# Perceiver layer on 8 cores: feed-forward weight transposes moved to the tail, attention keys masked for four heads, new instruction orders

## Chip, cores and metric

One Trainium2 chip, 8 cores. Each core computes 8 of the 64 sequences with its own copy of the program and of all weights; the cores don't talk to each other. The metric is the time on the device in microseconds of the slowest core.

## What is computed

Per sequence: 32 queries of 256 channels, a context of 257 rows of 192 channels.

```python
x = x + xattn(layernorm(x), ctx)     # layernorm again with gamma, beta; 16 heads of 64; keys and values from ctx;
                                     # softmax over the 257 context rows; out @ Wo + bo
x = x + attn(layernorm(x))           # layernorm again; qkv = xn @ W_qkv + b_qkv; 16 heads of 16; softmax over 32; @ W_proj + b_proj
x = x + ffn(layernorm(x))            # token shift: xr, xk mix x and the token before, with mu_r, mu_k
                                     # sigmoid(xr @ Wr.T) * (relu(xk @ Wk.T)**2 @ Wv.T)
```

## The kernel before

The kernel is written in engine programs with semaphores by hand. Four lists of steps (PE_ORDER, ACT_ORDER, DVE_ORDER, POOL_ORDER, lines 69 to 94) give the order in which each engine does its part of each step; an engine is strictly in order. A step's name is followed by the sequence (`S2:4`) or by the half of the tokens (`PT0.1`; a half is four sequences, 128 tokens). SyncE (SP) issues nearly all DMAs in one fixed order.

*Start.* XT0/XT1 transpose the normed inputs of the two halves. D0/D1 and G0/G1 are the queries of the first and second token half, each 16 matmuls (L455) into one bank, copied by ACT (L789); D1 and G1 share the bank probT. J0, J1, J2 transpose the key weights (DVE and ACT copy them, L994, L818), CN makes DVE's constants, among them `headm` and those from the mask. H0 to H2 (first half) and I0 to I2 (second) multiply queries with key weights, so that scores can be taken against the raw context (L497, L504); ACT makes their rounded upper parts (H0 to H5, I0 to I5 on ACT, L797) and DVE the lower parts (L1003). The scores of a sequence wait for these.

*Loop over eight sequences j.* CT:j transposes the context (PE L515, ACT L823, DVE L1028), CU/CL split it into upper and lower parts (ACT L828, DVE L1034 and L1035, which signals `c_lower`). S0 to S3 are the scores of four heads each (PE L535), masked on DVE (L1043), exponentials on ACT (L835), reciprocals R on DVE, normalised by GpSimd (N0, N1, L372). P0, P1 transpose the probabilities (PE L546, ACT copies L841), U and L split them (ACT L849, GpSimd L382). AC weighs the context with them (L560 to L566; ACT L854, L856, DVE L1053), LP takes the last context row's. F0, F1, F2 transpose the feed-forward weights Wr, Wk, Wv (PE L595, four transposes each into the bank `post`); ACT copies Wr and Wv with one instruction each (L907), Wk with four that also scale it (L912). They are loaded early into tiles that are used only in the tail (x1, hn, hT). The context rows come through four slots, cx_in; a slot is loaded again when `c_lower` of its former sequence is there.

*Tail, for the two halves (.0 and .1), interleaved.* OM, OT0, OT1: value weights; WO: output projection; B0 to B3: layer norm on DVE (GpSimd takes the power, RB); T0, T1: transposes; QT, KT0, KT1: queries and keys of the self-attention (L662); VR: its values (L671), copied by ACT in four pieces (L877). For each half, DVE writes every 128 key channels once per head and masks them with `headm` (L1078, 128 partitions by 8 heads by 128 tokens), so that one matmul per sequence gives the scores of eight heads (SC0, SC1, L677, into one bank each). DVE subtracts the maximum (L1084, L1086), ACT takes the exponential E0, E1 (L893), PT0 and PT1 transpose (L684), PV weighs (L690), T4, PJ project, C0 to C3 and T3 norm and transpose, FK, FR, FV are the feed-forward matmuls, YO the last sum. Z steps are matmuls without use on PE (L717), which the program puts where PE would wait; O are the same at the start.

Each bank of PSUM has a chain of users: a step on PE waits until the step that had the bank before has been copied out (`same_bank_before`). Lines in the time rows are lines of this kernel.

Of the kernel before, what the change touches and what calls it, by code (L numbers as in the profile page):

```python
# [1224 lines left out]
```

## Time and profile before

| | us |
|---|---|
| median of 3 runs (lowest, highest) | 130.33 (127.61, 130.74) |
| the profiled execution | 128.83 |
| its span, slowest core (cores: 124.3 to 127.0) | 127.0 |
| busy: PE, DVE, ACT, POOL | 118.7, 81.8, 83.8, 51.7 |
| granted TensorE clock | 1.0 on all cores but one (0.999) |

The profiled execution is one run of the program on the chip, read on its slowest core; its span goes from that core's first instruction to its last, and the device's time is 1.83 us more. In the rows, PE is TensorE, PEld its weight loads, DVE VectorE, ACT ScalarE, POOL GpSimd, SPq SyncE's DMA queue. A matmul on 4-byte floats shows as two instructions. A row of a time line gives the start in us from the span's start, the length, the engine, the line, the operation with the tiles it writes and reads and how many instructions stand in the row; square brackets hold the engine's idle time before it and what ended that. Lengths of matmuls overlap, since they are pipelined: the distance from one start to the next says more. By the chain of work that ended last, PE holds 60% of the span, ACT 9%, DMA 8%, DVE 6%, POOL 5%.

### The profile page before, as it was taken

To read this page: it belongs to the slowest core of one execution; us is meant where nothing else is said; L and a number is where in the kernel's file an instruction comes from. 1 tells how busy PE (TensorE), PEld (TensorE's weight loads), DVE (VectorE), ACT (ScalarE), POOL (GpSimd) and SP (SyncE) were. 2 spreads that over 40 slices of the span, in tenths; PEclk is the share of its full clock that TensorE was granted. 3 is DMA by queue.
4 is the path that set the end of the run, shared out by engine and by line. 5 is a ranking of instruction groups with operands and counts; after the bars stand their busy time and mean duration, and the time that the engine had idled before them with its cause. 6 is when DMAs were issued, how large, how long until landed. Compare 5 with 4: busy or idle time off the path is not lost.

```text
span 127.0 us, 3139 instructions; the slowest of 8 cores (124.3 to 127.0 us)
## 1 busy us (share of the span) xinstructions
PE 118.7 (93%) x1146; PEld 103.2 (81%) x1146; DVE 81.8 (64%) x232; ACT 83.8 (66%) x222; POOL 51.7 (41%) x98
## 2 busy tenths in 40 slices
...
DMA packets 9538, 9.19 MB, mean 72 GB/s; under 512 B 2938, under 2 KB 8116, under 8 KB 9524
## 3 DMA queue, kind: packets, MB, share of 16 engines
...
q8 instruction: 9, 0.15, 0.5%
...
HBM read 8.70 MB, written 0.26 MB: 71 GB/s over the span
## 4 chain that ended last, share of the span: by engine, by line
PE 60%; ACT 9%; DMA 8%; DVE 6%; POOL 5%; SPq 5%; issue 3%; ACTq 0%; DVEq 0%
PE score L535 9%; DMA acm<-in_L_xattn_Wkv 8%; PE probT L546 4%; ACT pr L835 4%; PE score L606 3%; PE ac_tail L646 3%; PE probT L455 3%; PE post L646 3%; POOL pr L372 3%; PE probT L717 2%; PE ac_main L565 2%; POOL prT_l L382 2%; PE ac_tail L566 2%; SPq L309 2%; PE ac_main L560 2%
## 5 line engine op out<-in xcount | busy, mean ns | idle before, releaser
L372 POOL TENSOR_SCALAR pr<-pr,rsum,poison 128x257 f32<-128x257 f32 x32 | 18.1, 575 | 15.9 <-DVE rsum L1049 15.9
L382 POOL TENSOR_TENSOR prT_l<-prT,prT_h 128x512 fp32r<-128x512 f32 x16 | 20.8, 1301 | 4.4 <-ACT prT_h L849 4.3
L1043 DVE CUSTOM_DVE_ANT_0 sm<-score,mbias 128x257 f32<-128x257 f32 x32 | 13.3, 420 | 10.0 <-ACT pr L835 6.8
L835 ACT ACTIVATE pr<-sm,nmx 128x257 f32<-128x257 f32 x32 | 16.1, 506 | 0.2 <-DVE nmx L1043 0.2
L398 POOL TENSOR_TENSOR lw<-lw,minus_half 128x1 f32<-128x1 f32 x6 | 3.4, 559 | 28.1 <-DVE lw L979 28.0
L535 PE MATMUL score<-cT_h,qk_h 128*128 128x258 f32 x32 | 11.0, 343 | 0.0
L849 ACT ACTIVATE prT_h<-prT 128x512 fp32r<-128x512 f32 x16 | 9.9, 628 | 0.6 <-PE ac_tail L566 0.5
L841 ACT ACTIVATE prT<-probT 128x512 f32<-128x512 f32 x16 | 9.5, 597 | 1.1 <-PE probT L546 0.9
L546 PE MATMUL probT<-ident,pr 128*128 128x128 f32 x64 | 9.8, 275 | 0.0
L535 PE MATMUL score<-cT_h,qk_t 128*128 128x258 f32 x32 | 9.1, 284 | 0.0
L535 PE MATMUL score<-cT_l,qk_h 128*128 128x258 f32 x32 | 9.1, 283 | 0.0
L535 PE MATMUL score<-cT_h,qk_l 128*128 128x258 f32 x32 | 9.1, 283 | 0.0
L535 PE MATMUL score<-cT_l,qk_t 128*128 128x258 f32 x32 | 9.0, 283 | 0.0
L854 ACT ACTIVATE acm<-ac_main 128x512 f32<-128x512 f32 x8 | 4.8, 598 | 5.2 <-PE ac_tail L566 5.2
L365 POOL CAST cT_h<-left_h 128x2 fp32r<-128x2 f32 x8 | 1.5, 186 | 16.3 <-DVE left_l L1008 14.2
L546 PEld LDWEIGHTS probT<-ident,pr 128*128 128x128 f32 x64 | 7.3, 141 | 0.8 <-issue 0.4
L717 PE MATMUL score<-ident 128*128 128x128 f32 x32 | 6.4, 377 | 1.5 <-POOL ident L402 1.5
L1053 DVE TENSOR_TENSOR act_<-ac_tail,act_low 64x512 f32<-64x512 f32 x8 | 5.5, 682 | 2.9 <-ACT act_low L856 2.9
L717 PEld LDWEIGHTS score<-ident 128*128 128x128 f32 x32 | 6.0, 288 | 1.5 <-POOL ident L402 1.5
L560 PE MATMUL ac_main<-prT_h,c_hl 128*128 128x512 f32 x16 | 6.9, 430 | 0.0
L535 PEld LDWEIGHTS score<-cT_h,qk_h 128*128 128x128 f32 x32 | 6.0, 188 | 1.0 <-issue 0.3
L565 PE MATMUL ac_main<-prT_l,c_hl 128*128 128x512 f32 x16 | 6.4, 398 | 0.3 <-POOL prT_l L382 0.3
...
## 6 DMA issues: line engine op xcount, KB each, us to landing
...
```

What stands on the lines that cost most here:

```text
L372: last = pool.tensor_scalar(p, p, rsum[:, j % 2, t:t + 1], poison[:, 0:1], ALU.mult, ALU.mult)
L382: pool.tensor_tensor(prT_l[:, :, cut], prT[:, :, cut], prT_h[:, :, cut], ALU.subtract).then_inc(prob_lower, 1)
L535: last = pe.matmul(score[t % 2][:, 0:NK + 1], q[:, j, tile], c, start=(i == 0), stop=(i == len(products) - 1))
L546: last = pe.transpose(probT[:, m * 256 + i * P:m * 256 + (i + 1) * P], pr[j % 2][:, 2 * half + i, m * P:(m + 1) * P], ident[:])
L560: pe.matmul(ac_main[:], c[:, m, UPPER], prT_h[:, m, :], start=(m == 0), stop=False)
L565: pe.matmul(ac_main[:], c[:, m, UPPER], prT_l[:, m, :], start=False, stop=(m == 1))
L646: last = pe.matmul(bank[:, 0:DM], qT[:, k, part], wo[:, k, :], start=(k == 0), stop=(k == NPAIR - 1))
L717: pe.matmul(bank[:, 0:P], ident[:], ident[:], start=True, stop=True)
L835: act.activation(pr[j % 2][:, t, :], sm[:, t % 2, :], ACT.Exp, bias=nmx[:, j % 2, t:t + 1], scale=-1.0, accum_out=ssum[:, j % 2, t:t + 1]) ...
L841: act.activation(prT[:, :, half * 256:(half + 1) * 256], probT[:].rearrange("p (m c) -> p m c", m=2), ACT.Copy).then_inc(probT_copied, 1)
L849: act.activation(prT_h[:, :, cut], prT[:, :, cut], ACT.Copy).then_inc(prob_upper, 1)
L1043: dve.tensor_tensor_reduce(sm[:, t % 2, :], score[t % 2][:, 0:NK], mbias[:], DH ** -0.5, BIG, ALU.add, ALU.min, nmx[:, j % 2, t:t + 1]).th ...
```

## The change

1. F0, F1, F2 move out of the loop. PE does F0 behind the last loop step, F1 and F2 behind SC1.0; they write the bank probT instead of `post`. ACT copies F0 behind QT.0, F1 behind VR.0, F2 behind T4.0. The weights are loaded later, into the first three context slots, each as soon as its last context has been split (SP waits for `c_lower` 5, 6, 7). FR, FK and FV wait for the copies; a Z step also waits for the copies so far.
2. The keys are masked for four heads instead of eight: a key chunk of 128 channels is split in two halves of 64 rows, and each scores step does one matmul per sequence and half, into both score banks. So DVE can start on the first bank only after SC1. The heads come in another order, which the loads of the value bias and of the projection weights make good; these are cut in two DMAs each.
3. All four orders are new. In the start G1 follows D1 directly and DVE makes its constants first; in the tail VR.0 precedes SC0.0, one Z step stands where seven stood, and some other steps change places.

The diff, without the orders' middle parts for DVE and GpSimd and without declarations:

```diff
 PE_ORDER = (
-    "VA XT0 O O O O XT1 D0 J0 G0 J2 O LF CT:0 H0 J1 D1 CT:1 H1 H2 S0:0 I0 S1:0 G1 CT:2 S2:0 S3:0 I1 S0:1 P0:0 S1:1 CT:3 "
-    "P1:0 S2:1 S3:1 I2 S0:2 S1:2 P0:1 S2:2 AC:0 S3:2 P1:1 CT:4 S0:3 VB S1:3 LV P0:2 AC:1 S2:3 S3:3 P1:2 S0:4 F0 CT:5 S1:4 "
-    "S2:4 P0:3 S3:4 AC:2 LP:0 S0:5 P1:3 S1:5 CT:6 P0:4 S2:5 F1 AC:3 LP:1 S3:5 S0:6 P1:4 S1:6 S2:6 F2 CT:7 P0:5 AC:4 S3:6 "
-    "S0:7 P1:5 S1:7 LP:2 S2:7 OM.0 LP:3 P0:6 AC:5 LP:4 P1:6 OT0.0 OT1.0 S3:7 LP:5 P0:7 AC:6 LP:6 P1:7 WO.0 AC:7 LP:7 Z T1.0 "
-    "T0.0 OM.1 OT0.1 KT1.0 QT.0 KT0.0 OT1.1 WO.1 SC0.0 VR.0 SC1.0 Z Z Z Z Z Z Z PT0.0 PT1.0 T0.1 T1.1 PV.0 KT0.1 QT.1 T4.0 "
-    "KT1.1 VR.1 SC0.1 SC1.1 PJ.0 Z Z PT0.1 Z PT1.1 Z PV.1 Z Z T4.1 Z Z T3.0 Z PJ.1 FK.0 Z FR.0 T3.1 FV.0 FK.1 FR.1 Z FV.1").split()
+    "VA XT0 O O XT1 O O D0 J0 G0 J2 O LF CT:0 H0 J1 D1 G1 CT:1 H1 H2 S0:0 I0 CT:2 S1:0 S2:0 S3:0 I1 S0:1 P0:0 S1:1 CT:3 "
+    "S2:1 P1:0 S3:1 I2 S0:2 S1:2 P0:1 S2:2 AC:0 CT:4 P1:1 S3:2 VB S0:3 S1:3 LV P0:2 AC:1 S2:3 S3:3 P1:2 S0:4 CT:5 S1:4 P0:3 "
+    "S2:4 S3:4 AC:2 LP:0 S0:5 P1:3 S1:5 S2:5 CT:6 P0:4 AC:3 S3:5 S0:6 P1:4 LP:1 S1:6 S2:6 CT:7 P0:5 S3:6 AC:4 LP:2 S0:7 "
+    "P1:5 S1:7 OM.0 LP:3 S2:7 P0:6 AC:5 LP:4 P1:6 OT0.0 OT1.0 LP:5 S3:7 P0:7 AC:6 LP:6 P1:7 WO.0 AC:7 LP:7 F0 T0.0 T1.0 "
+    "OM.1 OT0.1 OT1.1 KT0.0 QT.0 KT1.0 WO.1 VR.0 Z SC0.0 SC1.0 F1 F2 PT0.0 PT1.0 T0.1 T1.1 PV.0 KT1.1 KT0.1 QT.1 T4.0 VR.1 "
+    "SC0.1 SC1.1 PJ.0 Z Z Z Z PT0.1 PT1.1 Z PV.1 Z Z T4.1 Z Z T3.0 Z PJ.1 FK.0 FR.0 T3.1 FV.0 FK.1 FR.1 Z FV.1").split()
...
 ACT_ORDER = (
-    "VA XT0 XT1 D0 LF G0 CT:0 CU:0 H0 J1 H1 D1 CT:1 H2 H3 H4 H5 I0 I1 CU:1 S0:0 G1 S1:0 S2:0 CT:2 S3:0 I2 P0:0 I3 U0:0 S0:1 "
-    "S1:1 P1:0 S2:1 U1:0 CT:3 S3:1 I4 S0:2 S1:2 I5 P0:1 S2:2 AC:0 U0:1 VB P1:1 U1:1 CT:4 CU:2 P0:2 S3:2 LV S0:3 S1:3 AC:1 "
-    "U0:2 P1:2 S2:3 CU:3 S3:3 U1:2 S0:4 F0 S1:4 CT:5 P0:3 S2:4 S3:4 AC:2 P1:3 U0:3 U1:3 CT:6 S0:5 CU:4 P0:4 S1:5 F1 S2:5 "
-    "U0:4 AC:3 P1:4 U1:4 S3:5 P0:5 S0:6 CT:7 S1:6 F2 S2:6 U0:5 CU:5 S3:6 P1:5 AC:4 CU:6 U1:5 S0:7 S1:7 P0:6 AC:5 U0:6 P1:6 "
-    "U1:6 S2:7 S3:7 OT0.0 P0:7 CU:7 U0:7 AC:6 P1:7 U1:7 AC:7 T0.0 OT0.1 QT.0 VR.0 E0.0 E1.0 PT0.0 PT1.0 T0.1 QT.1 T4.0 VR.1 "
-    "E0.1 E1.1 PT0.1 PT1.1 T4.1 T3.0 XM.0 FK.0 T3.1 XM.1 FR.0 FK.1 FR.1").split()
+    "VA XT0 XT1 D0 G0 LF CU:0 CT:0 H0 H1 J1 D1 CT:1 G1 H2 H3 H4 H5 CU:1 I0 S0:0 I1 S1:0 CT:2 S2:0 S3:0 I2 P0:0 I3 S0:1 S1:1 "
+    "P1:0 U0:0 S2:1 CT:3 I4 U1:0 I5 S3:1 S0:2 P0:1 S1:2 U0:1 AC:0 VB S2:2 CU:2 P1:1 U1:1 LV CT:4 S3:2 P0:2 S0:3 S1:3 AC:1 "
+    "S2:3 P1:2 U0:2 S3:3 U1:2 CT:5 S0:4 S1:4 P0:3 S2:4 CU:3 S3:4 AC:2 U0:3 P1:3 U1:3 CU:4 CT:6 S0:5 P0:4 S1:5 S2:5 AC:3 "
+    "U0:4 S3:5 P1:4 U1:4 CT:7 S0:6 S1:6 P0:5 CU:5 S2:6 CU:6 S3:6 U0:5 AC:4 P1:5 U1:5 P0:6 S0:7 S1:7 U0:6 P1:6 AC:5 U1:6 "
+    "OT0.0 S2:7 S3:7 P0:7 AC:6 CU:7 U0:7 P1:7 U1:7 AC:7 T0.0 OT0.1 QT.0 F0 VR.0 F1 E0.0 E1.0 PT0.0 PT1.0 T0.1 QT.1 T4.0 F2 "
+    "VR.1 E0.1 E1.1 PT0.1 PT1.1 T4.1 T3.0 XM.0 FK.0 FR.0 T3.1 XM.1 FK.1 FR.1").split()
...
 DVE_ORDER = (
-    "J0 CN J2 CL:0 CT:0 H0 H1 LF H2 H3 CT:1 H4 S0:0 H5 S1:0 I0 S2:0 R0:0 S3:0 I1 R1:0 CT:2 S0:1 S1:1 I2 I3 S2:1 R0:1 S3:1 "
...
+    "CN J0 J2 CT:0 H0 CL:0 H1 LF CT:1 H2 H3 S0:0 H4 H5 S1:0 I0 S2:0 R0:0 S3:0 I1 R1:0 CT:2 S0:1 I2 S1:1 I3 S2:1 R0:1 S3:1 "
...
-    "S0:7 R1:6 CL:5 S1:7 LP:2 AC:4 CL:6 LP:3 S2:7 R0:7 AC:5 LP:4 S3:7 LP:5 R1:7 CL:7 OT1.0 AC:6 WO.0 B0.0 B1.0 B2.0 LP:6 "
-    "B3.0 LP:7 T1.0 AC:7 OT1.1 KT1.0 KT0.0 WO.1 B0.1 B1.1 B2.1 SC0.0 SC1.0 B3.1 SM1.0 SM0.0 SG.0 T1.1 SR.0 PV.0 KT0.1 KT1.1 "
-    "SC0.1 SC1.1 PJ.0 SM0.1 SM1.1 C0.0 SG.1 SR.1 C1.0 C2.0 PV.1 C3.0 X3.0 PJ.1 C0.1 C1.1 C2.1 XR.0 C3.1 KA.0 X3.1 XR.1 KA.1 "
-    "FV.0 YO.0 FV.1 YO.1").split()
...
+    "S0:7 CL:5 LP:2 AC:4 S1:7 R1:6 CL:6 LP:3 R0:7 S2:7 LP:4 AC:5 S3:7 OT1.0 R1:7 LP:5 LP:6 AC:6 CL:7 WO.0 B0.0 B1.0 B2.0 "
+    "B3.0 LP:7 AC:7 T1.0 KT1.0 OT1.1 KT0.0 WO.1 B0.1 B1.1 SC1.0 B2.1 SC0.0 B3.1 SM1.0 SM0.0 SG.0 T1.1 SR.0 PV.0 KT0.1 KT1.1 "
+    "SC0.1 SC1.1 PJ.0 SM0.1 SM1.1 SG.1 C0.0 SR.1 C1.0 C2.0 PV.1 C3.0 X3.0 PJ.1 C0.1 C1.1 C2.1 XR.0 C3.1 KA.0 X3.1 FV.0 XR.1 "
+    "KA.1 YO.0 FV.1 YO.1").split()
...
-        headm = sb("headm", [P, 8])
+        headm = sb("headm", [P, 4])
...
-        ffn_in = [x1, hn, hT]
+        ffn_in = cx_in[0:3]
...
-        keys_masked = [t.rearrange("p (c h t) -> p c h t", c=2, h=8) for t in scratch]
-        p2T = [t[:, 0:512].rearrange("p (c q) -> p c q", c=4) for t in scratch]
+        keys_masked = [t[:, 0:1024].rearrange("p (c h t) -> p c h t", c=2, h=4) for t in scratch]
+        p2T = [t[:, 1024:1536].rearrange("p (c q) -> p c q", c=4) for t in scratch]
...
+        N_VALUES, N_WEIGHTS, N_SMALL, N_LAST = 3, 6, 7, 2 * NT
...
-            sp.dma_start(vec_rest[8:14, :], bqkv.rearrange("(k p) -> k p", p=P)).then_inc(small_in, 16)
+            sp.dma_start(vec_rest[8:12, :], bqkv[0:2 * DM].rearrange("(k p) -> k p", p=P)).then_inc(small_in, 16)
+            quads = bqkv[2 * DM:3 * DM].rearrange("(c g p) -> c g p", g=2, p=64)
+            for c in range(2):
+                sp.dma_start(vec_rest[12:14, c * 64:(c + 1) * 64], quads[c]).then_inc(small_in, 16)
             sp.wait_ge(c_lower, 1)
             load_ctx(NCTX)
-            for n, w in enumerate((Wr, Wk, Wv)):
-                sp.dma_start(ffn_in[n][:], w.rearrange("(k p) c -> p k c", p=P)).then_inc(ffn_staged, 16)
             sp.dma_start(wo[:], Wo.rearrange("(k p) n -> p k n", p=P)).then_inc(weights_in, 16)
             sp.dma_start(wqkv[:], Wqkv.rearrange("(k p) n -> p k n", p=P)).then_inc(weights_in, 16)
-            sp.dma_start(wproj[:], Wproj.rearrange("(k p) n -> p k n", p=P)).then_inc(weights_in, 16)
+            quads = Wproj.rearrange("(c g p) n -> c p g n", g=2, p=64)
+            for c in range(2):
+                sp.dma_start(wproj[c * 64:(c + 1) * 64], quads[c]).then_inc(weights_in, 16)
...
+            for n, w in enumerate((Wr, Wk, Wv)):
+                sp.wait_ge(c_lower, NB - NCTX + n + 1)
+                sp.dma_start(ffn_in[n][:], w.rearrange("(k p) c -> p k c", p=P)).then_inc(ffn_staged[n], 16)
...
             def ffn_transposes(n):
-                pe.wait_ge(ffn_staged, 16 * N_FFN)
-                if n == 0:
-                    pe.wait_ge(values_copied, 1)
-                    pe.wait_ge(small_ready, 1)
-                else:
-                    pe.wait_ge(ffn_copied, n)
+                pe.wait_ge(ffn_staged[n], 16)
+                pe.wait_ge(probT_copied, 2 * NB)
+                after(pe, ffn_copied, n)
                 for kd in range(2):
                     for kc in range(2):
-                        last = pe.transpose(post[:, kc * DM + kd * P:kc * DM + (kd + 1) * P],
+                        last = pe.transpose(probT[:, kc * DM + kd * P:kc * DM + (kd + 1) * P],
                                             ffn_in[n][:, kd, kc * P:(kc + 1) * P], ident[:])
                 last.then_inc(ffn_full, 1)
...
                 if a == 0:
-                    pe.wait_ge(ffn_copied, N_FFN)
+                    pe.wait_ge(values_copied, 1)
...
+                if name[0:2] in ("FK", "FV"):
+                    pe.wait_ge(ffn_copied, 2 if name[1] == "K" else N_FFN)
...
                     c = int(name[2])
+                    both = bank_of("SC0", a), bank_of("SC1", a)
+                    if c == 0:
+                        for before in same_bank_before("SC1", a):
+                            pe.wait_ge(*copied(*before))
                     for b in range(HB):
                         at = (HB * a + b) * NQ
-                        last = pe.matmul(bank[b * NQ:(b + 1) * NQ, 0:256], q2T[:, c, at:at + NQ],
-                                         keys_masked[a][:, c, :, b * NQ:(b + 1) * NQ], start=True, stop=True)
+                        for g in range(2):
+                            rows = slice(g * 64, g * 64 + 64)
+                            last = pe.matmul(both[g][b * NQ:(b + 1) * NQ, c * P:(c + 1) * P], q2T[rows, c, at:at + NQ],
+                                             keys_masked[a][rows, c, :, b * NQ:(b + 1) * NQ], start=True, stop=True)
...
+                    pe.wait_ge(ffn_copied, 1)
...
                 elif name == "Z":
                     pe.wait_ge(probT_copied, 2 * NB)
+                    after(pe, ffn_copied, transposed)
                     keep_clock(probT)
...
@@ -904,12 +920,12 @@
                 act.wait_ge(ffn_full, n + 1)
                 if n != 1:
                     dst = wrT if n == 0 else wvT
-                    act.activation(dst[:].rearrange("p k d -> p (k d)"), post[:], ACT.Copy).then_inc(ffn_copied, 1)
+                    act.activation(dst[:].rearrange("p k d -> p (k d)"), probT[:], ACT.Copy).then_inc(ffn_copied, 1)
                     return
...
+                        last = act.activation(dst[:, k, :], probT[:, k * DM:(k + 1) * DM], ACT.Copy, scale=cols[:, mu, k:k + 1])
...
+                dve.tensor_reduce(headm[:], ident[:].rearrange("p (g h d) -> p h g d", g=2, d=SD), AX.XY, ALU.add).then_inc(consts_made, 1)
...
-                dve.wait_ge(post_full, CLOSING_NTH[name, a])
+                dve.wait_ge(post_full, CLOSING_NTH["SC1" if name == "SC0" else name, a])
...
-                    last = dve.scalar_tensor_tensor(out=keys_masked[a][:, c], in0=bank[:, 0:TP].unsqueeze(1).broadcast_to([P, 8, TP]),
-                                                    scalar=bcol[:, 2 + c:3 + c], in1=headm[:].unsqueeze(2).broadcast_to([P, 8, TP]),
+                    last = dve.scalar_tensor_tensor(out=keys_masked[a][:, c], in0=bank[:, 0:TP].unsqueeze(1).broadcast_to([P, 4, TP]),
+                                                    scalar=bcol[:, 2 + c:3 + c], in1=headm[:].unsqueeze(2).broadcast_to([P, 4, TP]),
                                                     op0=ALU.add, op1=ALU.mult)
```

## Rows read from the trace of the kernel before

**Rows 1.** Stages: us, busy (x) of PE, PEld, DVE, ACT, POOL, granted clock, DMA share, GB/s
```profile
32.00:46.00 14.00, 14.00 (x124) 11.84 (x123) 9.99 (x36) 13.20 (x38) 10.36 (x18) 1.00 0.46 141
46.00:60.00 14.00, 14.00 (x101) 12.95 (x100) 9.52 (x33) 13.83 (x38) 10.83 (x22) 1.00 0.16 41
```

**Rows 2.** Chain that ended last: start us, us, engine, what
```profile
18.39 1.80 PE probT L455 x16
...
52.88 0.48 ACT wrT L907
...
65.43 0.44 PE post L595 x4
...
68.84 0.26 ACT wvT L907
```

**Rows 3.** Time line of PE, start: start us, us, operation, idle before
```profile
20.86 0.37 PE L497 MATMUL ac_main<-qT,nwk 64*128 64x128 f32 x1 [0.25 <-ACT qT L789]
20.87 0.37 PE L497 MATMUL ac_tail<-qT,nwk 64*128 64x128 f32 x1
```

**Rows 4.** Time line of ACT, start
```profile
20.21 0.60 ACT L789 ACTIVATE qT<-probT 128x512 f32<-128x512 f32 x1
...
22.07 0.66 ACT L797 ACTIVATE qk_h<-ac_main 128x256 fp32r<-128x256 f32 x2 [0.77 <-PE ac_tail L497]
...
31.32 0.65 ACT L797 ACTIVATE qk_h<-pre 128x256 fp32r<-128x256 f32 x2
```

**Rows 5.** Time line of DVE, start
```profile
11.86 0.69 DVE L994 TENSOR_SCALAR nwk<-ac_main 128x512 f32<-128x512 f32 x1 [4.17 <-PE ac_main L467]
...
14.49 0.69 DVE L994 TENSOR_SCALAR nwkt<-aux 128x512 f32<-128x512 f32 x1
```

**Rows 6.** Time line of ACT, loop: first scaled copy of Wk, and what follows
```profile
61.06 0.83 ACT L912 ACTIVATE wk_now<-post,cols 128x256 f32<-128x256 f32 x2
...
62.49 0.53 ACT L835 ACTIVATE pr<-sm,nmx 128x257 f32<-128x257 f32 x1
```

**Rows 7.** Time line of DVE, loop: the end of CL:6
```profile
75.64 0.41 DVE L1035 TENSOR_TENSOR c_hl<-cx_in,c_hl 128x256 fp32r<-128x256 f32 x1
```

**Rows 8.** Time line of ACT, tail
```profile
89.85 0.60 ACT L854 ACTIVATE acm<-ac_main 128x512 f32<-128x512 f32 x1 [3.22 <-PE ac_tail L566]
...
101.55 1.54 ACT L877 ACTIVATE vb<-aux 32x256 f32<-32x256 f32 x4 [5.99 <-PE aux L671]
...
108.62 1.54 ACT L877 ACTIVATE vb<-score 32x256 f32<-32x256 f32 x4 [0.58 <-PE score L671]
```

**Rows 9.** Time line of PE, tail
```profile
99.94 0.64 PE L677 MATMUL pre<-kM,q2T 128*32 128x256 f32 x8
100.40 1.08 PE L671 MATMUL aux<-wqkv,hT 128*32 128x64 f32 x64
101.30 0.61 PE L677 MATMUL post<-kM,q2T 128*32 128x256 f32 x8
101.84 1.83 PE L717 MATMUL probT<-ident 128*128 128x128 f32 x14
103.67 0.41 PE L684 MATMUL pre<-ident,sc 128*128 128x128 f32 x2
...
105.28 0.68 PE L662 MATMUL score<-hT,wqkv 128*128 128x128 f32 x4
...
108.37 0.61 PE L677 MATMUL score<-wq,q2T 128*32 128x256 f32 x8
108.99 0.64 PE L677 MATMUL ac_tail<-wq,q2T 128*32 128x256 f32 x8
```

**Rows 10.** Time line of DVE, tail: keys of KT1.1, first step on SC0.1
```profile
107.56 1.28 DVE L1078 SCALAR_TENSOR_TENSOR wq<-ac_main,bcol,headm 128x1024 f32<-128x1024 f32 x1 [0.28 <-PE ac_main L662]
...
109.05 0.42 DVE L1084 TENSOR_REDUCE smx<-score 128x8 f32<-128x256 f32 x1 [0.21 <-PE score L677]
```

**Rows 11.** Stage table of PE alone: us, PE busy (x), clock, DMA share, GB/s
```profile
14.00:16.00 2.00, 0.84 (x9) 1.00 0.82 230
```

More of the change, by code:

```diff
@@ L69 @@
 PE_ORDER = (
[5 rows of a table removed]
-    "KT1.1 VR.1 SC0.1 SC1.1 PJ.0 Z Z PT0.1 Z PT1.1 Z PV.1 Z Z T4.1 Z Z T3.0 Z PJ.1 FK.0 Z FR.0 T3.1 FV.0 FK.1 FR.1 Z FV.1").split()
-ACT_ORDER = (
[5 rows of a table removed]
-    "E0.1 E1.1 PT0.1 PT1.1 T4.1 T3.0 XM.0 FK.0 T3.1 XM.1 FR.0 FK.1 FR.1").split()
-DVE_ORDER = (
[6 rows of a table removed]
-    "FV.0 YO.0 FV.1 YO.1").split()
[5 rows of a table added]
+    "SC0.1 SC1.1 PJ.0 Z Z Z Z PT0.1 PT1.1 Z PV.1 Z Z T4.1 Z Z T3.0 Z PJ.1 FK.0 FR.0 T3.1 FV.0 FK.1 FR.1 Z FV.1").split()
+ACT_ORDER = (
[5 rows of a table added]
+    "VR.1 E0.1 E1.1 PT0.1 PT1.1 T4.1 T3.0 XM.0 FK.0 FR.0 T3.1 XM.1 FK.1 FR.1").split()
+DVE_ORDER = (
[6 rows of a table added]
+    "KA.1 YO.0 FV.1 YO.1").split()
 POOL_ORDER = (
-    "CT:1 N0:0 CT:2 N1:0 L0:0 CT:3 N0:1 L1:0 N1:1 N0:2 L0:1 CT:4 L1:1 N1:2 CT:5 N0:3 L0:2 L1:2 N1:3 N0:4 CT:6 N1:4 L0:3 "
-    "L1:3 CT:7 N0:5 L0:4 L1:4 N1:5 N0:6 L0:5 N1:6 L1:5 N0:7 L0:6 L1:6 N1:7 L0:7 XB L1:7 RB.0 RB.1 X1.0 RC.0 X1.1 RC.1").split()
+    "CT:1 N0:0 N1:0 CT:2 N0:1 CT:3 L0:0 L1:0 N1:1 L0:1 N0:2 CT:4 L1:1 N1:2 N0:3 L0:2 CT:5 L1:2 N1:3 N0:4 CT:6 L0:3 L1:3 "
+    "N1:4 N0:5 L0:4 CT:7 L1:4 N1:5 N0:6 L0:5 L1:5 N1:6 N0:7 XB L0:6 L1:6 N1:7 L0:7 L1:7 RB.0 X1.0 RB.1 RC.0 X1.1 RC.1").split()
 N_WARM = 11
 LN_STAGES = 4
+N_FFN = 3
 NORMS = "x0", "x1", "B0", "B1", "C0", "C1"
@@ L215, in perceiver_layer @@
         values_in, weights_in, wq_in, wq_rest_in, mask_in, small_in = sem("values_in"), sem("weights_in"), sem("wq_in"), sem("wq_rest_in"), sem("mask_in"), sem("small_in")
-        wk_staged, left_staged, ffn_staged, ln1_in = [sem(f"wk_staged{n}") for n in range(3)], sem("left_staged"), sem("ffn_staged"), sem("ln1_in")
+        wk_staged, left_staged, ffn_staged, ln1_in = [sem(f"wk_staged{n}") for n in range(3)], sem("left_staged"), [sem(f"ffn_staged{n}") for n in range(N_FFN)], sem("ln1_in")
         ln1_full, ln1_ready, small_full, small_ready = (sem(n) for n in ("ln1_full", "ln1_ready", "small_full", "small_ready"))
@@ L297, in perceiver_layer @@
         block = es.enter_context(nc.Block())
-        N_VALUES, N_WEIGHTS, N_FFN, N_SMALL, N_LAST = 3, 5, 3, 5, 2 * NT
+        N_VALUES, N_WEIGHTS, N_SMALL, N_LAST = 3, 6, 7, 2 * NT
         N_CTX_DMA, CONSTS = 2, 5
```

6 lines of the change are left out of this document (3 added, 3 removed), and 4 rows, old and new, of the table DVE_ORDER.

## Prediction

> **What bounds the kernel now.** I read the page first, then the table of stages, the chain of work that ended last, and the time lines of TensorE (PE), ScalarE (ACT) and VectorE (DVE) at the start and in the tail. The page ranks PE as the busiest engine, with ACT and DVE near two thirds of the span. That is an average. In the two stages from 32 to 60 us PE is busy all the time, and ACT for 13.20 and 13.83 of 14 us [rows 1]: the loop over the eight sequences sits against both engines at once, so a saving on one counts only as far as the other follows. The chain agrees: it runs mostly on PE, crosses to ACT, and holds three pieces of the feed-forward weights, two copies on ACT and one set of transposes on PE [rows 2]. The tail (from about 90 us) is another regime: PE leads, with fillers (step Z) where it waits for the softmax on ACT, and later the chain runs on DVE.
>
> The places where the change acts follow in order of time.
>
> **Start, steps D1 to I2: a loss.** Before, PE runs D1 (16 matmuls, 18.39 + 1.80) [rows 2], does CT:1 while ACT copies D1, and starts H1 at 20.86 [rows 3], the moment that copy is done (20.21 + 0.60) [rows 4]. G1 comes only after the scores S1:0. The new order is J1 D1 G1 CT:1 H1. G1 writes the same bank as D1, so it waits for that copy too and then takes D1's time again, 1.80; CT:1 now comes behind it instead of in the wait, 0.44 by the four transposes of F2 [rows 2]. H1 is thus late by 1.80 + 0.44 = 2.24 us. Queued behind H1 on PE are H2, the first scores and I0; on ACT the copies H2 to H5, which start at 22.07 before [rows 4]; on DVE their lower parts; and the scores wait for these. A second, small delay: DVE now makes its constants (which wait for the mask) ahead of J0. J0 stood at 11.86, ahead of them, and J2 at 14.49, behind them [rows 5]; now both stand behind, so J2 ends 0.6 us later, of which the wait for the first context on PE hides all but about 0.2. So ACT starts H2 some 2.4 us later. Given back before I2 (31.32) [rows 4]: G1's copy, about 0.5, moves into ACT's new gap, and some 0.4 of ACT's short waits and of CU:0, which now comes earlier. **Term 1: +1.5 us.** Bounds: G1 itself is only moved, so counting PE's work alone the delay is 2.4 less 1.4 of G1 (its 1.80 less the 0.4 in which PE would have waited anyway), 1.0; at most everything but G1's copy reaches the loop, with 0.2 of it, 2.1. So +1.0 to +2.1.
>
> **Loop: a gain.** Removed from PE: three sets of four transposes at 0.44, 1.3 us. Removed from ACT: two copies, 0.48 each [rows 2], and the four scaled copies of Wk, 61.06 to 62.49, 1.43 [rows 6]: 2.4 us in all. If ACT alone set the pace the gain would be 2.4; by the chain, which holds only three of the pieces, 0.48 + 0.44 + 0.26 = 1.2 [rows 2]; if the reordered steps put new waits between the engines, I allow half of that, 0.6. I take PE's 1.3, since PE has no idle time in these stages [rows 1]. **Term 2: -1.3 us** (-2.4 to -0.6). The start's delay is not absorbed here: neither engine has slack.
>
> The loads of Wr, Wk, Wv (three DMA issues) move on SyncE's queue behind the last context load; each waits for one more of DVE's steps CL:4 to CL:6, the last of which ends at 76.05 [rows 7]. Behind them in that queue stand only the output stores. Wv's transposes come at about 104, 28 us later, so the loads cost nothing; without that cover F2 would hold up PE, and the second softmax behind it, for as long as the load takes. The three more small DMAs (bias and projection in halves) sit in the same early queue, long before their use: nothing. F0 takes 0.44 on PE in a filler's place, but OM.1, two steps on, waits for ACT's copy of the weighed context (89.85 + 0.60 = 90.45) anyway [rows 8]: nothing. F0's own copy falls into 5.99 us of ACT's idle time ahead of VR.0 [rows 8]: nothing; each would cost its 0.4 to 0.5 without that cover.
>
> **Tail, first half: a loss.** PE leaves WO.1 at 99.94. Before, it then does SC0.0, VR.0, SC1.0, the fillers of seven Z steps, and PT0.0 at 103.67 [rows 9], when ACT has finished VR.0 (101.55 + 1.54) [rows 8] and the first exponential. After, VR.0 comes first, 0.90 (100.40 to 101.30) [rows 9], so ACT starts its copies at 100.9 and ends them at 102.5. Then ACT's order has F1, 1.43, ahead of both exponentials: 103.9. PE's order has F2 ahead of PT0.0, and F2 waits for F1's copy out of the shared bank: F2 from 104.0, PT0.0 at 104.4. So F1 and F2 don't fit into the fillers' place; PT0.0 is 0.75 later. The new scores are not on this path.
>
> **Tail, second half.** The scores SC0 and SC1 were 8 matmuls each of 256 columns, 0.46 a step (99.94 to 100.40) [rows 9]. Now they are 16 of 128 columns, each on 64 rows. Key products on two row halves already start 10 ns apart (20.86 and 20.87) [rows 3], so eight may run at once, 0.23 a step; if only four do, 0.46. I take 0.23, as that row is nearest. The masked keys halve from 1024 to 512 elements, so about 0.64 of 1.28, four times on DVE. Before, SC1.1 waited for one: 107.56 + 1.28 = 108.84 [rows 10] against its start at 108.99 [rows 9]. But DVE now starts SC0.1 only when SC1.1 is done too, as each score bank holds heads of both steps. Before, DVE began it at 109.05 [rows 10], 0.68 after PE's SC0.1 at 108.37 [rows 9], of which 0.46 was the step and 0.22 latency. After, SC0.1 starts at 109.12, and two steps and the latency end at 109.8: again 0.75 later. So cheaper scores and keys only pay for the joint wait. F2's copy, 0.48, fits ACT's 0.58 of idle time ahead of VR.1 [rows 8]. A filler ahead of FR.0 goes, 0.26 (two of 14 in 1.83) [rows 9]; FR.0 also waits for DVE's mix, so I take 0.15. **Term 3: +0.75 - 0.15 = +0.6 us** (with four at once +1.05; 0 if the exponentials and the cheaper steps catch up in full).
>
> **Sum.** +1.5 - 1.3 + 0.6 = +0.8 us on the span of 127.0, so 127.8; the profiled execution took 128.83, 1.83 around its span, so 129.6. The median of the runs shown is 130.33, 1.5 above the profiled one, so 131.1. Bounds: 1.0 - 2.4 + 0 = -1.4 and 2.1 - 0.6 + 1.05 = +2.6, that is 128.9 to 132.9.
>
> **Rivals.**
> *A, the forecast*: 131.1, chance 0.62, its own range 128.9 to 132.9.
> *B, ACT is the real bound of the loop*: then the loop gives 2.4 and the start costs 1.0: 1.0 - 2.4 + 0.2 = -1.2, 129.1. For it: ACT's 13.83 of 14 us; against it: PE's 14.00 [rows 1]. To pass 2% the start and the tail would have to be free as well. Chance 0.20, of which 0.08 past 2%.
> *C, PE's clock falls in the tail*: the 14 filler matmuls, 1.83 us [rows 9], are gone; between SC1.0 and PV.0, some 3.7 us, PE has only fourteen transposes, with about 2 us of idle time between F1 and F2. It decides from a clock that stays at the lower level for over half of that stretch (0.8 + 1.9 = 2.7). For it: no gap in this trace is as long. Against it: PE was busy only 0.84 of the 2.00 us from 14 to 16 and the clock stayed at 1.00 [rows 11]. The Trainium skill (TensorE: Matmul & The Clock Gate, Part 1) says that the slow level is the default and that activity releases it; by that rule the fillers earned their place and taking them out gives C's time; the trace of before, at 1.00 all through, shows nothing against or for it. Chance 0.10.
> *D, the late start spreads*: if ACT's and DVE's lateness at 32 us reaches the next sequences and the loop gives only 0.6: 2.1 - 0.6 + 1.05 = +2.6, 132.9 or more. Chance 0.08.
>
> **Numbers.** 2% is 2.6 us here, about what a measurement of this kernel can tell from no change. Faster past it: 0.08 of B. Slower past it: C's 0.10 and D's 0.08, 0.18. Within: 0.74. Range for 8 in 10: 128.6 to 133.2, A's bounds with 0.3 on each side, which takes in most of B and some of D, and leaves out C.
>
> **What would show it.** Start: G1 right behind D1's copy, H1 at about 23.3 instead of 20.86, I2's copies on ACT near 32.8 (wrong if near 31.5). Loop: its end, the start of WO.0, 0.2 us later than before, or 1.4 earlier by B. Tail: from WO.1's end to PT0.0 4.4 to 4.5 us instead of 3.7, with F1's copies between VR.0 and the exponentials; a keys instruction of about 0.64; the two score steps in about 0.5 us, 0.9 if only four run at once. Clock: 1.00 in every stage; less in the tail is C. The forecast goes wrong most easily in term 2, where two engines are full.

## The result, and the profile after

| | before | after |
|---|---|---|
| median, lowest to highest (4 runs each, side by side) | 128.97, 127.42 to 130.74 | 129.64, 128.49 to 142.25 |
| ratio to before, 95% interval | | 1.013 [1.0078, 1.0182] |
| the profiled execution, its span | 128.83, 127.0 | 129.67, 127.9 |

The time rose by 1.3%, within 2%. The ratios here leave disturbed executions out, which the medians and highest values hold; so the ratio is the number to read. Behind one number stand three large movements. First the cores of the changed kernel: span and mean granted clock of three of the eight.

```profile
core 1: 127.9 us, clock 0.987
core 2: 125.7 us, clock 1.000
...
core 5: 126.8 us, clock 0.982
```

The slowest core has lost clock; core 7 (126.9, 0.982) is the third. Where it is lost is shown under the tail.

**How the stretches are read.** When PE reaches J1's first transposes hangs on loads that land ahead of it (key weights, first context, mask), and that moment differs between cores and executions (from 14.6 to 19.0 us). So I count from J1, and cut at the scores S0:1, at PE's first instruction behind WO.1, at PT0.0, and at the start of the last sum on DVE. On one row the cores agree within 0.15 us unless more values stand; but with the start of before a core whose weights land late shows up to 0.3 less, and with the loop order of before some cores another 0.3 less at WO.1:

| us | J1 to S0:1 | J1 to WO.1's end | WO.1's end to PT0.0 | WO.1's end to the last sum |
|---|---|---|---|---|
| before | 13.42 | 82.48 | 3.72 | 24.48 |
| after | 14.70 | 81.65 | 4.92; cores 1, 5, 7: 5.33, 5.00, 5.09 | 25.83; cores 1, 5, 7: 27.13 to 27.18 |

Up to WO.1 the kernel gained 0.83, in the tail it lost 1.35, and on three cores 2.7: net +0.5 and +1.8. In each of the three executions behind the ratio the slowest core is one whose mean clock is low (0.983 to 0.987; only the profiled one has a trace), and 1.3% of 129 is 1.7.

**Start.** The time line of PE of the changed kernel (core 1), steps J1, D1, G1, H1, answers to [rows 2] and [rows 3]:

```profile
16.54 0.66 PE L474 MATMUL ac_tail<-ident,acm 128*128 128x128 f32 x4
17.04 1.95 PE L462 MATMUL probT<-xnT,wq 128*128 128x128 f32 x16
19.94 2.05 PE L462 MATMUL probT<-xnT,wq 128*128 128x128 f32 x16 [0.95 <-ACT qT L805]
...
22.36 0.37 PE L504 MATMUL ac_main<-qT,nwk 64*128 64x128 f32 x1
```

G1 waits 0.95 for ACT's copy of D1, as both use one bank, and H1 stands behind it. ACT's time line answers to [rows 4], its I2:

```profile
32.18 0.64 ACT L813 ACTIVATE qk_h<-pre 128x256 fp32r<-128x256 f32 x2
```

Counted from J1 on a core of like start (core 2 of both kernels), H1 comes 5.81 behind J1 where it came 3.40, and I2 15.63 where it came 13.86: 2.4 and 1.8 later.

Ahead of J1 lies a cost that the table doesn't hold. DVE's constants wait for the mask, and both copies of the key weights now stand behind them, where the first stood ahead. On cores 0 and 1 the mask landed late. DVE of core 1, the first step on the mask and the second copy:

```profile
12.45 0.42 DVE L1031 TENSOR_REDUCE poison<-kM 128x1 f32<-128x257 uint8 x1 [4.87 <-DMA kM<-in_mask_1x1xSxS_bk]
...
13.98 0.68 DVE L1010 TENSOR_SCALAR nwkt<-aux 128x512 f32<-128x512 f32 x1
```

PE's next step, CT:0, waited 0.86 for that copy (1.47 on core 0; 0.34 on the other cores). In the order of before this copy would have come 0.60 earlier, where the first now stands (13.38); that is an estimate from these rows and was not run.

**Loop.** Stage table of the changed kernel, answering to [rows 1]: PE, PEld, DVE, ACT, POOL, clock, DMA.

```profile
32.00:46.00 14.00, 13.92 (x123) 11.60 (x123) 11.38 (x42) 13.50 (x41) 9.84 (x21) 1.00 0.19 54
46.00:60.00 14.00, 14.00 (x98) 12.73 (x97) 7.70 (x29) 13.77 (x37) 11.34 (x19) 1.00 0.16 41
```

The busy shares are as before. Work that has left such a stage doesn't show as idle time; the next work moves up. What did change is the chain of work that ended last: from 40 to 80 us it now runs on PE alone (core 2). What it ran on before is read under e9 to e12.

**Tail.** PE of the changed kernel, core 1, behind WO.1 (answers to [rows 9]); the score step is shown by its first two of 32 instructions:

```profile
98.16 1.10 PE L677 MATMUL aux<-wqkv,hT 128*32 128x64 f32 x64
99.19 0.49 PE L730 MATMUL probT<-ident 128*128 128x128 f32 x2
99.61 0.29 PE L689 MATMUL pre<-kM,q2T 64*32 64x128 f32 x1
99.62 0.29 PE L689 MATMUL post<-kM,q2T 64*32 64x128 f32 x1
...
100.21 0.66 PE L599 MATMUL probT<-ident,cx_in 128*128 128x128 f32 x4
102.61 1.09 PE L599 MATMUL probT<-ident,cx_in 128*128 128x128 f32 x4 [1.75 <-ACT wk_before L928]
103.49 0.64 PE L696 MATMUL pre<-ident,sc 128*128 128x128 f32 x2
```

ACT in the same stretch (answers to [rows 8]): the values, F1's four copies, both exponentials.

```profile
99.33 1.54 ACT L893 ACTIVATE vb<-aux 32x256 f32<-32x256 f32 x4 [3.85 <-PE aux L677]
100.90 0.84 ACT L928 ACTIVATE wk_now<-probT,cols 128x256 f32<-128x256 f32 x2
101.63 0.84 ACT L928 ACTIVATE wk_before<-probT,cols 128x256 f32<-128x256 f32 x2
102.34 0.74 ACT L909 ACTIVATE sc<-sc 128x256 f32<-128x256 f32 x2
```

DVE, a key chunk and the first step on SC0.1 (answers to [rows 10]):

```profile
107.12 0.75 DVE L1094 SCALAR_TENSOR_TENSOR wq<-ac_tail,bcol,headm 128x512 f32<-128x512 f32 x1 [0.64 <-PE ac_tail L668]
...
109.93 0.42 DVE L1100 TENSOR_REDUCE smx<-score 128x8 f32<-128x256 f32 x1 [1.40 <-PE ac_tail L689]
```

And PE by the microsecond, core 1: length, busy, granted clock.

```profile
101.00:102.00 1.00, 0.00 (x0) 1.00 0.00 0
102.00:103.00 1.00, 0.39 (x2) 0.76 0.00 0
103.00:104.00 1.00, 1.00 (x7) 0.50 0.00 0
104.00:105.00 1.00, 1.00 (x9) 0.50 0.00 0
105.00:106.00 1.00, 1.00 (x33) 0.53 0.00 0
106.00:107.00 1.00, 1.00 (x9) 1.00 0.00 0
```

After the idle time between F1 and F2 the clock stands at its lower level (1.2 GHz) from before 103 to 106. On core 2, with the same steps, the same stretch ran at 1.00.

### The profile page after: what moved, and what is told of

The parts are those of the page before. It is cut to its first block, busy times and chain, and to the rows that moved or that the text cites. A ratio compares the mean times of both kernels' runs of the same rounds, so it can differ in the third digit from the quotient of the medians.

```text
span 127.9 us, 3192 instructions; the slowest of 8 cores (125.4 to 127.9 us)
## 1 busy us (share of the span) xinstructions
PE 118.0 (92%) x1164; PEld 102.9 (80%) x1164; DVE 77.1 (60%) x232; ACT 84.1 (66%) x222; POOL 51.9 (41%) x98
## 4 chain that ended last, share of the span: by engine, by line
PE 71%; DVE 11%; DMA 7%; ACT 6%; ACTq 2%; issue 2%
PE score L542 14%; DMA kM<-in_mask_1x1xSxS_bk 7%; PE probT L553 5%; PE ac_main L567 3%; PE ac_tail L569 3%; PE ac_main L572 3%; PE ac_main L568 3%; PE ac_tail L573 3%; PE score L610 3%; PE aux L522 3%; PE post L652 3%; PE ac_tail L652 3%; DVE qk_l L1019 2%; DVE qk_t L1019 2%; PE probT L599 2%; PE probT L462 2%
## 5 line engine op out<-in xcount | busy, mean ns | idle before, releaser
L1044 DVE TENSOR_TENSOR cT_l<-aux,cT_h 128x512 fp32r<-128x512 f32 x8 | 5.5, 689 | 6.2 <-ACT cT_h L839 6.1
L462 PE MATMUL probT<-xnT,wq 128*128 128x128 f32 x48 | 6.0, 279 | 1.0 <-ACT qT L805 1.0
```

Of the source, the lines that this page charges most:

```text
L462: last = pe.matmul(Q_BANKS[name][:, i * TP:(i + 1) * TP], wq[:, k, pair * P:(pair + 1) * P], xnT[:, k, tokens], start=(k == 0), stop=(k == 1))
L1044: dve.tensor_tensor(cT_l[j % 2][:, :, 0:NKF], aux[:].rearrange("p (k m) -> p k m", k=2), cT_h[j % 2][:, :, 0:NKF], ALU.subtract).then_inc( ...
```

## The experiments

Ratios are to the kernel before, which ran beside each group of runs; medians of before were 127.87 (first four), 128.68 (next four) and 128.59 (last four). Stretches are read as above, on all cores.

**Fillers between F1 and F2** (e1_fill). Changed kernel; a step Y is a Z into another bank.

```diff
-WO.1 VR.0 Z SC0.0 SC1.0 F1 F2 PT0.0
+WO.1 VR.0 Z SC0.0 SC1.0 F1 Y Y Y Y Y Y Y F2 PT0.0
```

> The changed kernel with seven fillers (matmuls of the identity into the idle bank ac_main) on PE between F1 and F2, nothing else. In the changed kernel's profile three of eight cores show a clock at its lower level for about 3 us behind F2's wait and end 1.3 us later from WO.1's end (27.15 against 25.83 us to the last DVE step; 24.48 in the kernel before). Theory: the missing fillers are the cause, so every core shows 1.00 there and 25.8 us from WO.1's end; time about 1.0 us less than the changed kernel, 0.4 above the kernel before (ratio 1.003). Rival: the clock's fall is chance or comes from the transposes; then some cores still show it, and the ratio stays at 1.01.

The tail is 25.83 on all eight cores and its clock 1.00; PT0.0 is at 4.92 on all, so the fillers cost nothing, and the 1.3 us on three cores are the price of the fall. The missing fillers are what it needs: in the two traces without them (the changed kernel, and e3 below) the clock fell here on 5 of 16 cores, in the twelve traces with fillers on none of 96. The time, 1.0147 [1.0074, 1.0221], didn't fall: in the profiled execution the slowest core is core 6 (128.6). There the mask landed at 13.05, PE waited 1.34 for DVE's second copy of the key weights, and the clock fell behind that wait. PE of that core, by two microseconds:

```profile
14.00:16.00 2.00, 0.68 (x6) 1.00 1.00 213
16.00:18.00 2.00, 2.00 (x27) 0.70 0.70 195
18.00:20.00 2.00, 2.00 (x11) 0.50 1.12 206
```

Its J1 came at 17.43, where six of the cores had it at 15.1 to 15.8, and its S0:1 15.74 behind that instead of 14.70. That explains this execution. Three other executions had spans of 126.8 to 127.8 with no core's mean clock under 0.99, and most of their cores took 125.0 to 126.3. A few cores late ahead of J1 would give that, but these have no trace, so why this kernel as a whole came out no faster isn't shown. The next run speaks for it: its stretches are only 0.18 shorter, and its ratio is 1.0033.

**Exponentials ahead of F1** (e2_exp_first). Changed kernel with five fillers; F1's copies on ACT behind T0.1, F2 behind PV.1.

```diff
-PE:  SC1.0 F1 F2 PT0.0 ... PV.1 Z Z T4.1
+PE:  SC1.0 F1 Y Y Y Y Y PT0.0 ... PV.1 F2 T4.1
-ACT: VR.0 F1 E0.0 E1.0 PT0.0 PT1.0 T0.1 QT.1 T4.0 F2 VR.1 ... PT1.1 T4.1
+ACT: VR.0 E0.0 E1.0 PT0.0 PT1.0 T0.1 F1 QT.1 T4.0 VR.1 ... PT1.1 F2 T4.1
```

> The changed kernel with the two exponentials, PT0, PT1 and T0.1 ahead of F1's copies on ACT, F2 moved from ahead of PT0.0 to the place of two fillers behind PV.1, and five fillers behind F1. Theory: F1's copies (1.44 us) and F2's wait hold PT0.0 up; without them WO.1's end to PT0.0 falls from 4.9 to about 3.7 us and to the last DVE step from 25.83 to 24.5 or a little less, with the clock at 1.00; time about 2.2 us less than the changed kernel, ratio to the kernel before 0.993. Rival: the joint wait for both score steps is the tail's loss; then the end still comes 25.3 us or more after WO.1 and the ratio is 1.00 or above.

PT0.0 came at 4.55 and the tail at 25.65: F1's place is worth 0.37 of the 1.20 in the first half, and 0.18 at the end. 1.0033 [0.9988, 1.0079]. What holds PT0.0 now is the first exponential, E0.0. ACT of this run (core 0, WO.1 ends at 97.15), then DVE's first and last instruction on the two score banks:

```profile
98.32 1.54 ACT L895 ACTIVATE vb<-aux 32x256 f32<-32x256 f32 x4 [3.85 <-PE aux L677]
101.14 0.72 ACT L911 ACTIVATE sc<-sc 128x256 f32<-128x256 f32 x2 [1.28 <-DVE sc L1104]
```

```profile
99.38 0.42 DVE L1102 TENSOR_REDUCE smx<-post 128x8 f32<-128x256 f32 x1 [1.01 <-PE post L689]
...
100.69 0.42 DVE L1104 TENSOR_TENSOR sc<-pre,smx 128x256 f32<-128x256 f32 x1
```

ACT is done with the values at 99.86 and waits 1.28 for DVE. E0.0 needs DVE's SC0.0 (bank `pre`), and DVE's new order has SC1.0 (bank `post`) ahead of it: SC1.0 ends at 100.26, SC0.0 at 101.11. So some 0.85 of the wait comes from this exchange, an estimate from the rows that was not run. The scores themselves reach DVE only 0.27 later than in e5 below, which has the old order (2.23 behind WO.1's end for 1.96). With F1 taken away, this wait shows.

**Start of before in the changed kernel** (e3_start) and **start of after in the kernel before** (e4_start_alone). All steps ahead of S0:1 (P0:0 on ACT), on PE:

```diff
-... J1 D1 G1 CT:1 H1 H2 S0:0 I0 CT:2 S1:0 S2:0 S3:0 I1 S0:1
+... J1 D1 CT:1 H1 H2 S0:0 I0 S1:0 G1 CT:2 S2:0 S3:0 I1 S0:1
```

> The changed kernel with the start of the three orders (PE to S0:1, ACT to P0:0, DVE to S0:1) as in the kernel before: G1 behind S1:0 again, J0 ahead of the constants. Theory: the start costs 1.5 us; J1's transposes to WO.1's end falls from 81.64 to about 80.1 us (82.49 in the kernel before), ratio about 1.001 (the tail stays as it is). Rival: the loop takes up the late start; then the stretch stays at 81.4 or more and the ratio at 1.01.

> The kernel before with the changed kernel's start of the three orders, nothing else. Theory: J1's transposes to WO.1's end grows from 82.49 to about 84.0 us, ratio 1.012. Rival (the loop of the kernel before takes it up): 82.7 or less, ratio 1.00.

J1 to WO.1's end: 80.0 for 81.65 (e3), and 84.15 for 82.48 (e4); the tails stay at 25.82 (27.41 on the cores whose clock fell) and 24.47. So the start costs 1.65 to 1.67, whichever loop follows. Of it, 1.28 is seen at S0:1 (14.70 for 13.42); at the first low product of AC:0 all of it is there (core 6: 24.15 behind J1 in e4, 22.48 in the kernel before), and at AC:7 it is still 1.73. 0.9939 [0.9896, 0.9981] and 1.0167 [1.0096, 1.0239].

**Masked keys alone, in two orders** (e5_mask_alone, e6_mask_scores_first). The kernel before with keys for four heads and the joint wait; e6 puts both scores first.

```diff
 e5: WO.1 SC0.0 VR.0 SC1.0 Z ...
+e6: WO.1 SC0.0 SC1.0 VR.0 Z ...
```

> The kernel before with one part of the change: keys masked for four heads, scores in two banks with the joint wait for SC1; every order of before, the feed-forward transposes still in the loop. Start and loop are before's: J1 to WO.1's end 82.5. What is asked is the tail, 24.48 in the kernel before and 25.83 in the changed one, of which 0.2 was seen to hang on F1's copies. If the joint wait costs what the first half lost, because VR.0 (0.90) stands between SC0.0 and SC1.0 so that the softmax on VectorE starts later by it, WO.1's end to PT0.0 is about 4.5 (before 3.72) and the tail about 25.3. If the loss came from the new orders alone, PT0.0 stays at 3.7, and since the keys cost 0.75 for 1.28 the tail is at or under 24.5. Time: by the first 1.006 of the kernel before, by the second 1.00.

> As the kernel with the masked keys alone, but with PE's steps SC0.0 SC1.0 VR.0 in this order: both scores first, the values behind them, so that the joint wait has nothing between its two steps. Both scores took about 0.5 together in the changed kernel, as long as SC0.0 alone took before, so VR.0 starts where it did. If the place of VR.0 is what makes the joint wait dear, WO.1's end to PT0.0 falls back to about 3.7 and the tail to 24.5 or, with the cheaper keys and scores of the second half, to 24.0 (0.997). If the joint wait or the two-bank form costs by itself, PT0.0 stays above 4.2 and the tail above 25.

e5: PT0.0 at 3.67, tail 24.79, 0.9994 [0.9947, 1.004]. e6: 3.89, 24.76, 1.0001 [0.9939, 1.0063]. The expectation for e5 missed: with VR.0 between the two scores the first half loses nothing, since ACT's copies of the values end last there in any case. The masked keys cost 0.3, and the second half of the tail holds it. DVE of e5, core 2:

```profile
105.22 0.75 DVE L1089 SCALAR_TENSOR_TENSOR wq<-ac_main,bcol,headm 128x512 f32<-128x512 f32 x1 [0.81 <-PE ac_main L667]
106.91 0.42 DVE L1095 TENSOR_REDUCE smx<-score 128x8 f32<-128x256 f32 x1 [0.95 <-PE ac_tail L688]
```

The chunk is 0.53 shorter than before (1.28), and DVE's idle time ahead of it is 0.53 longer (0.28 in [rows 10], here 0.81). The saving goes into a wait. Behind it the wait for both score banks is 0.95, where DVE waited 0.21 for one [rows 10].

**Feed-forward part alone** (e7_ffn_alone), and **both parts in the orders of before** (e8_both_scores_first). e8 is e7 with the masked keys and `SC0.0 SC1.0 VR.0`.

```diff
-loop: S0:4 F0 CT:5 ... S2:5 F1 AC:3 ... S2:6 F2 CT:7
+loop: S0:4 CT:5 ... S2:5 AC:3 ... S2:6 CT:7
-tail: LP:7 Z T1.0 ... SC1.0 Z Z Z Z Z Z Z PT0.0 ... PV.1 Z Z T4.1
+tail: LP:7 F0 T1.0 ... SC1.0 F1 Y Y Y Y Y PT0.0 ... PV.1 F2 T4.1
```

> The kernel before with the other part alone: F0, F1 and F2 out of the loop and their loads late, keys and scores as before, start and orders of before. In the tail F0 takes a filler's place, F1 stands with five fillers where seven stood, its copies on ACT behind both exponentials, and F2 takes the place of two fillers behind PV.1. If ACT's sum is what the loop gives (two copies of 0.48 and four of 1.43 in all), J1 to WO.1's end is 80.0 to 80.1 (82.48 before); if PE's three sets of transposes are, 81.2. The tail stays at 24.5 if these places are covered, and each step that is not covered shows as 0.4 or more. Time: 0.980 of the kernel before by the first, 0.990 by the second.

> Both parts of the change with the orders of the kernel before, except that PE does SC0.0 SC1.0 VR.0, F1 stands with five fillers ahead of PT0.0 and is copied behind the exponentials, and F2 stands behind PV.1. If loop and tail are separate terms, this is the loop of the feed-forward part alone (80.0) and the tail of the masked keys with the scores first (24.0 to 24.5): 0.976 to 0.980 of the kernel before. If the masked keys cost by themselves, the tail is over 25 and the time 0.986.

e7: J1 to WO.1's end 81.5 to 82.06, on four cores 82.0 to 82.06; tail 24.69; 0.9975 [0.9924, 1.0026]. e8: 82.0, tail 24.99, 0.9972 [0.9931, 1.0012]. Neither expectation held for the loop: the pieces are gone and only 0.5 came out. The three pieces in the tail cost 0.2, covered as they stand here.

**The new loop order** (e9 to e12). From S0:1 to WO.1 the orders of the changed kernel: on all engines with the pieces out (e9, else as e7), on all with the pieces in (e10), with the pieces out on PE only (e11) or on ACT, DVE and GpSimd (POOL) only (e12). The differences on PE at the end of the loop:

```diff
-... CT:7 P0:5 AC:4 S3:6 S0:7 P1:5 S1:7 LP:2 S2:7 OM.0 LP:3 P0:6 ...
+... CT:7 P0:5 S3:6 AC:4 LP:2 S0:7 P1:5 S1:7 OM.0 LP:3 S2:7 P0:6 ...
```

> As the kernel with the feed-forward part alone (keys and scores as before, start and tail of before, F0 to F2 in the tail), with one thing more: from the scores S0:1 to WO.1 all engines follow the orders of the changed kernel. The feed-forward part alone brought J1 to WO.1's end from 82.48 to 82.0, the changed kernel with the start of before had 80.0. If the orders make the difference, the loop is 80.0 and the tail stays at 24.69, -2.3 in all: 0.982 of the kernel before. If it is the masked keys or the new tail that let the loop end earlier, the loop stays at about 82.0 and the time at 0.997.

> The kernel before with nothing removed and nothing masked: only the orders from S0:1 to WO.1 are those of the changed kernel, with F0 to F2 in the loop at the neighbours that they had (ahead of CT:5, behind P0:4, behind S2:6). If the orders save by themselves and the removed pieces are a term beside them (0.5), J1 to WO.1's end is 80.5 (82.48 before), the tail 24.48, the time 0.985. If ACT's sum sets the pace of the loop and the orders only follow it, the 2.4 us of copies hold the loop at 82.4 and the time at 1.00.

> The feed-forward part alone with the changed kernel's loop order on TensorE only; ScalarE, VectorE and GpSimd keep theirs. If TensorE's order is what costs the 2.0 us between 82.0 and 80.0, J1 to WO.1's end falls to 80.0 to 80.5 (0.984); if the other engines' orders must follow, most of it stays: 81.5 to 83, since a step that one engine does early waits for another's late one.

> The feed-forward part alone with the changed kernel's loop orders on ScalarE, VectorE and GpSimd, and TensorE's order of before. If the gain comes from the engines that feed TensorE (copies of the softmax sooner), 80.0 to 80.5 (0.984); if TensorE's own order holds it back, 81.5 to 83. Read beside the run with TensorE's order alone: if both stay near 82, the gain belongs to the orders together.

| J1 to WO.1's end, us | loop order of before | of after |
|---|---|---|
| pieces in the loop | 82.48 (before) | 82.1 (e10) |
| pieces out | 82.0 (e7) | 80.2 (e9) |

| | J1 to WO.1's end | tail | ratio |
|---|---|---|---|
| e9 | 80.2 | 24.68 | 0.9803 [0.9728, 0.9877] |
| e10 | 82.1 | 24.47 | 1.0018 [0.9959, 1.0077] |
| e11 | 83.9 | 24.68 | 1.0102 [1.003, 1.0173] |
| e12 | 80.9 | 24.68 | 0.9896 [0.9811, 0.9981] |

Order alone gives 0.4, removal alone 0.5, both 2.3: they are not terms to be added. PE's new order among the old ones of the others costs 1.9; the others' new orders alone give 1.1. Why, is read from the stretch of the loop that held F0, F1 and F2, from the first low product of AC:1 to that of AC:4 (core 6; length, then busy of PE, PEld, DVE, ACT, POOL). The kernel before:

```profile
44.80:65.75 20.95, 20.63 (x146) 18.73 (x145) 13.96 (x47) 20.41 (x55) 15.87 (x27) 1.00 0.12 27
```

e7, the pieces out:

```profile
45.08:65.28 20.20, 19.53 (x135) 17.45 (x133) 13.28 (x47) 18.57 (x50) 16.20 (x27) 1.00 0.16 41
```

e10, new order, the pieces in:

```profile
44.64:66.34 21.70, 21.19 (x152) 19.46 (x150) 12.57 (x48) 21.33 (x58) 16.66 (x29) 1.00 0.11 27
```

e9, new order, the pieces out:

```profile
44.52:64.36 19.84, 19.84 (x140) 18.14 (x138) 12.30 (x48) 19.41 (x53) 16.54 (x29) 1.00 0.16 42
```

From before to e7 ACT's busy time falls by 1.84 and the stretch by 0.75 (by 0.43 on six of the eight cores). From e10 to e9 ACT's busy time falls by 1.92, PE's by 1.35, and the stretch by 1.86. (The new order has S3:6 inside this stretch, the old one behind it, so only kernels of one order compare.) All four keep ACT and PE nearly full, so the busy shares don't say which of them is the bound. The chain of work that ended last does. How much of it lies on each engine in this stretch (core 6; "issue" is time in which an engine waited for nothing that the profile shows):

| us | PE | ACT | GpSimd | DVE | issue |
|---|---|---|---|---|---|
| before | 5.5 | 6.6 | 6.4 | 0.6 | 1.9 |
| e7, pieces out | 6.3 | 3.1 | 6.4 | 2.3 | 2.1 |
| e10, new order | 5.8 | 11.7 | 0 | 0.9 | 3.3 |
| e9, both | 19.8 | 0 | 0 | 0 | 0 |

In the order of before a third engine is on it. Before, from 52.49 to 59.02, the chain runs on GpSimd, which normalises and then makes the lower parts:

```profile
52.49 1.11 POOL pr L372 x2
...
56.51 2.51 POOL prT_l L382 x2
```

Taking the pieces out leaves these 6.4 where they are (e7). The new order takes GpSimd off the chain, and then ACT with the pieces is the bound (e10). Only both leave PE alone. In e11 the 6.4 of GpSimd are back; e12, with the old order on PE only, has none. Which single exchange of steps takes GpSimd off was not tried.

e9 is the fastest of all: 1.97% under the kernel before.

## Why the prediction came out as it did

**The total.** 131.1 stood on the shown median of 130.33; beside 128.97 the same +0.8 means 129.8, and 129.64 was measured. The agreement hides two misses that cancel: the sum is +0.5 on cores at full clock and +1.7 by the ratio, made of larger terms of both signs. The spans agree by luck too: +0.9 for the +0.8 of the forecast is, between the slowest cores of the two profiled executions, -1.2 ahead of J1 (16.54 for 17.74), -0.6 from J1 to WO.1's end and +2.65 behind it.

**Term 1, start, +1.5 (+1.0 to +2.1): right behind J1.** 1.67 alone and 1.65 in the changed kernel. H1 is 2.4 later as worked out (23.3 for 20.86), I2 1.8 for the 1.5 of the sum, and the loop absorbed none of it. The "all but about 0.2" of DVE's constants ahead of J0 held on six cores; where the mask landed late, nothing hid their 0.6.

**Term 2, loop, -1.3: mis-sized, measured -2.48** (80.0 in e3 against 82.48), at the bound named for ACT alone. The step that failed is "I take PE's 1.3, since PE has no idle time in these stages". In the kernel before, the chain had only 5.5 of this stretch's 20.95 on PE; ACT and GpSimd had more. Removing the pieces in that order gave 0.5, less than PE's 1.3 and near my low bound. I had put new waits down to the reordered steps, but the wait for GpSimd was in the unreordered ones, and the new order ended it. GpSimd stands in no term and no rival. Rival B has the number, 2.4, but only part of the mechanism: ACT is the bound in the new order as long as the pieces are in (e10), and once they are out PE is (e9). F2's copy gave nothing that shows: in e10 it starts at 65.78, when the chain has been back on PE since 63.89.

**Term 3, tail, +0.6: mis-sized, +1.35 at full clock.** The first half has the mechanism of the prediction, F1's copies ahead of the exponentials and F2 behind them, but 1.20 for 0.75. On core 1, VR.0's copies start 1.17 behind PE's VR.0. The forecast had 0.96 (100.9 for a VR.0 that starts at 99.94), though the rows had 1.15 (101.55 and 100.40 [rows 8], [rows 9]). F1's copies last 1.57 up to 102.47 (1.43), and F2 starts 0.14 after them (0.1). "The new scores are not on this path" holds only in the presence of F1: without it (e2) PT0.0 gains 0.37 of 1.20. The next 0.66 are the distance from e2 (4.55) to e8 (3.89), which has the old order on all engines but for PE's scores; by the rows of e2 they come mostly from DVE's SC1.0 ahead of SC0.0, which the prediction doesn't name. The last 0.17 are e8's SC1.0 ahead of VR.0 (3.72 before). The second half was to gain 0.15 and lost 0.15. Its step "cheaper scores and keys only pay for the joint wait" is what e5 shows, at a cost of 0.3. A key chunk took 0.75 for my 0.64, and the two score steps of 32 instructions 0.6 up to the next step's start (99.61 to 100.21) for my 0.5.

So the tail's 1.35 splits as 0.31 for the masked keys (24.48 to e5), 0.20 for the feed-forward steps (to e8, 24.99), 0.66 for the new tail order (to e2, 25.65) and 0.18 for F1 and F2 where they stand (25.83).

**Rival C happened, on three of eight cores.** I gave it 0.10 and 3.7 us; it cost 1.3 (1.6 in e3), since the clock was back after some 3 us, when the first of the steps from the keys to SC1.1 that I had doubled had only just begun. Its point of decision, the clock low over half of that stretch, was not reached. The argument against it, [rows 11], was weak: 0.84 us of work in two at a clock of 1.00 is matched by 0.68 in e1, and there the clock was 0.70 and 0.50 in the stretches behind it. The Trainium skill (TensorE: Matmul & The Clock Gate, Part 1) says that the slow level is the default and activity releases it; by that rule the fillers were worth their place, and core 1 and e1's tail agree. Core 2, at 1.00 through the same steps, shows that the gap alone doesn't decide it.

**Rival D** didn't come: in e4 the late start costs at WO.1 what it costs at AC:0.
